# Six graph layers in 79 tiles of 128 nodes in place of 80

**Profile.** The page is one execution under the profiler, slowest core; times in us unless marked ns, Lnnn a source line. Parts: engine busy times, 40 slices in busy tenths (PEclk is TensorE's granted clock), DMA queues, the critical chain, the costliest instruction groups (busy, mean ns, idle before and its releaser), DMA issues.

```text
span 2518.4 us, 49008 instructions
## 1 busy us (share of the span) xinstructions
PE 2280.8 (91%) x11146; PEld 1853.7 (74%) x11147; DVE 1664.5 (66%) x3227; ACT 1205.1 (48%) x2591; POOL 998.0 (40%) x1135
## 2 busy tenths in 40 slices
PE   3236999999999999878999899999999999999998
PEld 2235777787887887656788688888788888887786
DVE  9866996677997777878777544444444445665454
ACT  2444565455665545989777533333333333112222
POOL 0674746554644221674654400311301310474533
PEclk9857999999999999999999999999999999999999
DMA  6474755453855453999888765644745553796653
GB/s 242 169 277 167 195 172 139 118 160 108 222 161 157 127 161 98 263 289 262 215 213 230 198 184 157 166 125 146 206 159 160 139 157 115 258 299 192 180 165 105
DMA packets 215599, 456.80 MB, mean 181 GB/s; under 512 B 29920, under 2 KB 31576, under 8 KB 210403
## 3 DMA queue, kind: packets, MB, share of 16 engines
q1 hardware_dynamic: 153042, 310.02, 36.5%
q0 software_dynamic: 62480, 145.96, 26.2%
HBM read 287.44 MB, written 168.92 MB: 181 GB/s over the span
## 4 chain that ended last, share of the span: by engine, by line
PE 63%; DVE 12%; issue 9%; DMA 6%; ACT 4%; POOL 2%; POOLq 1%; DVEq 1%; SPq 0%; ACTq 0%
PE bank L1121 18%; PE bank L1123 18%; PE bank L1122 18%; PE bank L1087 6%; PE bank L1113 3%; DMA X<-h 2%; DVE work L1800 2%; DVE work L1805 1%; DVE mvb L1448 1%; DVE work L1842 1%; DVE xlo L1789 1%; DMA X<-in_x 1%; DMA X<-h,gstage 1%; ACT work L1294 1%; ACT work L1304 1%
## 5 line engine op out<-in xcount | busy, mean ns | idle before, releaser
L1263 ACT CAST xhi<-bank 128x512 fp32r<-128x512 f32 x480 | 280.9, 585 | 659.6 <-PE bank L1087 656.8
L1842 DVE TENSOR_TENSOR work<-bank,bias 128x512 f32<-128x512 f32 x480 | 331.0, 690 | 375.8 <-PE bank L1123 365.3
L701 POOL DMA_INDIRECT G<-h,stage_i x192 | 205.4, 1070 | 619.6 <-DVE V L1903 552.3
L1789 DVE TENSOR_TENSOR xlo<-bank,xhi 128x512 fp32r<-128x512 f32 x480 | 329.5, 686 | 180.2 <-ACT xhi L1263 180.1
L1121 PE MATMUL bank<-W,xhi 128*128 128x512 f32 x960 | 404.5, 421 | 14.3 <-DVE xlo L1789 14.2
L1123 PE MATMUL bank<-W,xlo 128*128 128x512 f32 x960 | 382.9, 399 | 0.0
L1122 PE MATMUL bank<-W,xhi 128*128 128x512 f32 x960 | 382.9, 399 | 0.0
L1087 PE MATMUL bank<-ident,X 128*128 128x128 f32 x1920 | 291.4, 274 | 40.4 <-DMA X<-h 20.1
L1087 PEld LDWEIGHTS bank<-ident,X 128*128 128x128 f32 x1920 | 236.6, 141 | 118.5 <-issue 41.2
L1340 ACT CAST vhi<-bank 128x512 fp32r<-128x512 f32 x192 | 112.7, 587 | 426.6 <-PE bank L1113 426.6
L1121 PE MATMUL bank<-wspare,xhi 128*128 128x512 f32 x640 | 265.1, 414 | 8.2 <-DVE xlo L1789 8.2
(11 more groups left out here) (292 smaller groups left out, 4673.5 us busy)
## 6 DMA issues: line engine op xcount, KB each, us to landing
h<-OUT SPq DMA_DIRECT2D x400, 256.0 KB
X<-h SPq DMA_DIRECT2D x400, 256.0 KB
x<-Y SPq DMA_DIRECT2D x80, 256.0 KB, 5.2
XR<-x SPq DMA_DIRECT2D x80, 256.0 KB, 2.8
X<-in_x SPq DMA_DIRECT2D x10, 1024.0 KB, 6.9
XR<-in_x SPq DMA_DIRECT2D x10, 1024.0 KB, 6.9
h<-G SPq DMA_DIRECT2D x10, 1024.0 KB, 4.9
h<-OUT SPq DMA_DIRECT2D x10, 1024.0 KB, 4.9
```

The costliest lines, as they stand in the source:

```text
L701: pool.indirect_dma_start(out=G[:, j, :], out_offset=None, in_=H[l], in_offset=bass.IndirectOffsetOnAxis(ap=stage_i[:, j:j + 1], axis=0)). ...
L1263: nc.scalar.copy(xhi[:, j % 2, :, :].rearrange("p c k -> p (c k)"), psT[j % 2][:, :]).then_inc(xhi_ready, 1)
L1789: v.tensor_tensor(xlo[:, j % 2, :, :].rearrange("p c k -> p (c k)"), psT[j % 2][:, :], xhi[:, j % 2, :, :].bitcast(F32).rearrange("p c k - ...
L1842: v.tensor_tensor(HB[:, j % 2, :], psH[j % 2][:, :], bias[:, l, :], ALU.add).then_inc(hb_ready, 1)
```

**Starting point.**

| | before |
|---|---|
| median of 3 runs | 2525.58 us (2523.9 to 2526.74) |
| profiled execution, its own time | 2520.17 us |
| profiled execution, span | 2518.4 us |
| mean granted TensorE clock | 0.967 |
| TensorE (PE) busy | 2280.8 us (91%) |
| VectorE (DVE) busy | 1664.5 us (66%) |
| ScalarE (ACT) busy | 1205.1 us (48%) |
| GpSimd (POOL) busy | 998.0 us (40%) |
| gathers of the first neighbours (L701), one per heavy tile | 192 in six layers |
| chain of waits, by engine | PE 63%, DVE 12%, issue 9%, DMA 6% |

**Reference program.**

```python
h = relu(layernorm(x)); y = h
for i in range(3):                                   # layers 0 to 2
    agg = segment_sum(y[src], dst) * inv_cnt
    t = agg @ W_l[i].T + y @ W_r[i].T + b[i]
    y = relu(layernorm(t) * ln_g[i] + ln_b[i]) + y
x = x + y
h = relu(layernorm(x))
for l in range(3):                                   # layers 3 to 5
    neigh = segment_sum(h[src], dst) * inv_deg
    h = h @ Ws_self[l] + neigh @ Ws_neigh[l] + bs[l]
    if l != 2: h = relu(h)
out = x + h
```

**Change tried.** The node count padded to whole tiles is 79 tiles, and place 2 (`HOLE`) of the last quad is left out in every layer: no load, product or store of it. Semaphore counts keep their values, as the tile before the hole counts twice. The last tile of a layer follows on place 1, so that the two-deep buffers alternate through `parity`, which flips from layer to layer. The next layer's weights are turned in two tiles of the last quad (four batches, two a tile) in place of three, and their sum and splits are spread over three tiles in place of four. The order of the nodes is computed for the smaller total, with a few steps more on VectorE, and one more store of zeros for each layer tensor but the first is issued at the start.

```diff
+    HOLE = QUAD - 2
+    TOP = NP - P
...
+        def slots(q):
+            return [j for j in range(QUAD) if j != HOLE] if is_last(q) else list(range(QUAD))
+        def count(q, j):
+            return 2 if is_last(q) and j == HOLE - 1 else 1
+        def parity(l, q, j):
+            return (l + j + (1 if ends(q, j) else 0)) % 2
...
 TensorE, heavy_tile
-                if weights_next and j == 0:
-                    turn_next_weights(l + 1, 0)
+                if weights_next and j < HOLE:
+                    turn_next_weights(l + 1, 4 * j)
                 pe.wait_ge(xlo_ready, n + 1 + 2)
-                pe.wait_ge(hb_ready, n + 1)
-                products(acc, xhi[:, j % 2], xlo[:, j % 2], l, 0, True, False)
+                pe.wait_ge(hb_ready, n if ends(q, j) else n + 1)
+                products(acc, xhi[:, b], xlo[:, b], l, 0, True, False)
...
-                if weights_next and j < QUAD - 1:
-                    turn_next_weights(l + 1, 2 * j + 2)
+                if weights_next and j < HOLE:
+                    turn_next_weights(l + 1, 4 * j + 2)
...
-                    for j in range(QUAD):
+                    for j in slots(q):
                         heavy_tile(l, q, h, j)
...
 ScalarE, tile
-                    if turned_next and j == 0:
-                        copy_next_weights(l + 1, 0)
+                    if turned_next and j < HOLE:
+                        copy_next_weights(l + 1, 4 * j)
...
-                if weights_next and j > 1:
-                    high_next_weights(l + 1, 0, (2 * j - 4, 2 * j - 3))
+                if weights_next and not turned_next and j:
+                    high_next_weights(l + 1, 0, (0, 1) if j == 1 else (2, 3))
+                if turned_next and ends(q, j):
+                    high_next_weights(l + 1, 0, (2, 3))
...
-                if turned_next and j < QUAD - 1:
-                    copy_next_weights(l + 1, 2 * j + 2)
+                if turned_next and j < HOLE:
+                    copy_next_weights(l + 1, 4 * j + 2)
+                    if j:
+                        high_next_weights(l + 1, 0, (0, 1))
...
 VectorE, order of the nodes
-            link(v.tensor_scalar(nsm[:, 10:11], nsm[:, 4:5], -1.0, float(NP), ALU.mult, ALU.add))
+            link(v.tensor_scalar(nsm[:, 10:11], nsm[:, 4:5], -1.0, float(TOP), ALU.mult, ALU.add))
...
+            link(v.tensor_tensor(pos, pos, t0, ALU.add))
+            v.tensor_scalar(t1, pos, float(TOP), -2.0 * P, ALU.is_ge, ALU.mult)
+            link(v.tensor_scalar(t0, pos, float(TOP - P), float(P), ALU.is_ge, ALU.mult))
+            link(v.tensor_tensor(t0, t0, t1, ALU.add))
...
 VectorE, tile
-                    split_v(l, h, j)
+                    split_v(l, q, h, j)
+                    if weights_next and j == 0:
+                        sum_next_weights(l + 1)
                     complete_next(l, q, h, j)
-                    if weights_next and l + 1 < LA and j > 1:
-                        mean_next_weights(l + 1, 2 * j, 2)
+                    if weights_next and l + 1 < LA and j == 1:
+                        mean_next_weights(l + 1, 0, KC)
+                        mean_next_weights(l + 1, KC, 2)
+                    elif weights_next and l + 1 < LA and j:
+                        mean_next_weights(l + 1, KC + 2, 2)
...
-                if weights_next:
-                    if j == 0:
-                        sum_next_weights(l + 1)
-                    elif j == 1 and l + 1 < LA:
-                        mean_next_weights(l + 1, 0, KC)
-                    elif j > 1:
-                        low_next_weights(l + 1, 0, (2 * j - 4, 2 * j - 3))
+                if weights_next and j:
+                    low_next_weights(l + 1, 0, (0, 1) if j == 1 else (2, 3))
```

More of the change, by code:

```diff
@@ L35, in build_gnn @@
     K = 8
-    assert EC % LG == 0 and N < NP and NP == P * NT and E + K < FAR
+    HOLE = QUAD - 2
+    TOP = NP - P
+    assert EC % LG == 0 and N < TOP and NP == P * NT and E + K < FAR
     UNIT = 2 * P
@@ L351, in x_in @@
         def x_in(l, q, j):
-            return (x_loaded[j], 16 * ((l - 1) * NQ + q) + 16) if l else (x0_loaded[j], 16 * q + 16)
+            return (x_loaded[j], 16 * ((l - 1) * turns(j) + q) + 16) if l else (x0_loaded[j], 16 * q + 16)
         def within(value, low, high):
@@ L365, in is_last, with ends, turns, following @@
         def is_last(q):
-            return isinstance(q, int)
+            return isinstance(q, int) and q == NQ - 1
+        def slots(q):
+            return [j for j in range(QUAD) if j != HOLE] if is_last(q) else list(range(QUAD))
+        def ends(q, j):
+            return is_last(q) and j == QUAD - 1
+        def count(q, j):
+            return 2 if is_last(q) and j == HOLE - 1 else 1
+        def parity(l, q, j):
+            return (l + j + (1 if ends(q, j) else 0)) % 2
+        def turns(j):
+            return NQ - 1 if j == HOLE else NQ
+        def following(l, q, j):
+            if j < QUAD - 1:
+                return l, q, slots(q)[slots(q).index(j) + 1]
+            if not is_last(q):
+                return l, within(q + 1, 1, NQ - 1), 0
+            return (l + 1, 0, 0) if l < L - 1 else None
         def quad_before(q):
@@ L431, in _ @@
                 sp.dma_start(H[l][rows_of[l]:rows_of[l] + 1, :], zero_row[:, :]).then_inc(zero_rows, 16)
+                if l:
+                    sp.dma_start(H[l][TOP - P:TOP, :].rearrange("p (a d) -> p a d", a=2),
+                                 zeros[:, 0:D // 2].unsqueeze(1).broadcast_to([P, 2, D // 2])).then_inc(zero_rows, 16)
             with sp.Fori(0, NQ // 2 - 2) as i:
@@ L446, in load_tile @@
             def load_tile(l, q, j):
+                if j not in slots(q):
+                    return
                 n = (l * NQ + q) * QUAD + j
@@ L487, in _ @@
                     for j in range(QUAD):
-                        sp.wait_ge(out_stored[j], 16 * (l * NQ + 1))
+                        sp.wait_ge(out_stored[j], 16 * (l * turns(j) + 1))
                 def quad(q, loads=False):
@@ L513, in _ @@
                 else:
-                    with sp.Fori(1, NQ - 1) as q:
+                    with sp.Fori(1, NQ - 2) as q:
                         quad(q)
+                    quad(NQ - 2)
                 if l < L - 1:
+                    if l == 0:
+                        sp.wait_ge(x0_loaded[HOLE], 16 * NQ)
                     for j in range(QUAD):
@@ L521, in _ @@
                             store(l, NQ - 2, j + 1)
-                    for j in range(QUAD):
+                    for j in slots(NQ - 1):
                         store(l, NQ - 1, j)
@@ L525, in _ @@
                     for j in range(QUAD):
-                        sp.wait_ge(x1_stored[j], 16 * (NQ + 1))
+                        sp.wait_ge(x1_stored[j], 16 * (turns(j) + 1))
                 if l == L - 2:
+                    sp.wait_ge(y_loaded[HOLE], 16 * NQ)
                     for j in range(QUAD):
@@ L839, in gather_units @@
                     t = QUAD * q + j
-                    unit, units = units_of(pool, t)
-                    _, units_too = units_of(pool, t + 1)
-                    with pool.Fori(0, units + units_too) as k:
+                    unit, units = units_of(pool, t, 0)
+                    _, units_too = units_of(pool, t + 1, 0)
+                    with pool.Fori(0, within(units + units_too, 1, 2 * (E // UNIT + 1))) as k:
                         e = l * units_all + unit + k
@@ L866, in gather_x_again @@
                 wait_alone(pool, y_staged, n + 1)
+                if j == HOLE:
+                    wait_alone(pool, x1_ready, n + 1)
                 pool.indirect_dma_start(
@@ L973, in _ @@
                     for j in range(QUAD):
-                        pool.wait_ge(out_stored[j], 16 * (l * NQ + 1))
+                        pool.wait_ge(out_stored[j], 16 * (l * turns(j) + 1))
                 if l == LA - 1:
@@ L1083, in turn @@
                 pe.wait_ge(*x_in(l, q, j))
-                pe.wait_ge(xlo_ready, n + 1)
+                pe.wait_ge(xlo_ready, n if ends(q, j) else n + 1)
                 for c in range(KC):
-                    last = nc.tensor.transpose(psT[j % 2][:, c * P:(c + 1) * P], X[:, j, c, :], ident[:, :])
-                last.then_inc(xt_ready, 1)
+                    last = nc.tensor.transpose(psT[parity(l, q, j)][:, c * P:(c + 1) * P], X[:, j, c, :], ident[:, :])
+                last.then_inc(xt_ready, count(q, j))
             def sum_edges(l, q, h, j):
@@ L1113, in turn_v @@
                     last = nc.tensor.transpose(psVT[:, c * P:(c + 1) * P], V[:, c * P:(c + 1) * P], ident[:, :])
-                last.then_inc(v_turned, 1)
+                last.then_inc(v_turned, count(q, j))
             def products(h, hi, lo, l, m, first, final):
@@ L1129, in tile @@
                 n = (l * NQ + q) * QUAD + j
[L1130 to L1133, removed]
+                turn(*following(l, q, j))
                 pe.wait_ge(xlo_ready, n + 1 + 2)
```

(141 more changed lines are left out.)

68 lines of the change are left out of this document (33 added, 35 removed).

**Forecast.** TensorE was taken as the bound in the heavy stages. 2525.6 - 38.8 (six tiles) + 5 (weight boundaries) + 1 (order steps) = 2492.8 us, taken as 2491 us for somewhat less waiting, range 2483 to 2502.

**Effect.** New time over old: 0.9838, so faster.

The changed kernel takes 2483.92 us (median of four runs, 2480.8 to 2487.56), the kernel before 2524.74 us beside it (four runs, 2522.51 to 2526.74). The ratio is 0.9838, with a 95% interval of 0.9826 to 0.9849: faster by 1.6%, some 41 us. Each kernel was profiled once, and the profiled execution is one of its runs.

What follows compares the result with a forecast made beforehand.

Steps and rivals of the forecast that it cites:

- One heavy tile is worth 6.47 us, six of them 38.8 us: Last quad of each layer: leaving out one heavy tile saves 6.47 us of TensorE's path, 38.8 us over six.
- The next weights, prepared in three tiles, cost 1 us at each of five boundaries: Last quads preparing weights: fewer tiles share the weight steps, VectorE's 2.28 us sum precedes V; estimated 1 us waiting each.
- the pause at a layer's end keeps its length: Layer's end, while VectorE finishes the last tiles before the next product: the long pause stays unchanged, its steps being the same.
- The start is longer by 1 us for the new steps of the order: Ordering of the nodes: a few added VectorE steps cost about 1 us once.
- The strongest way to slower: Heavy nodes exceed 31 tiles (3968 nodes), four light tiles per layer turn heavy: 78 us, near 2569 us; chance one in ten.

**Why the prediction was right.**

The direction, the size and the range held: 2491 us was forecast with 2483 to 2502, and 2483.92 us measured. That the range held owes something to luck: the result lies 0.9 us above its lower end, since a gain of 9 us was missed and only partly balanced by a cost of 3 us that was missed too. The main cause is the one that was forecast. A whole heavy tile fell out of a stage in which TensorE has no idle time: with the tile left out and the old order kept the kernel took 2493.17 us against 2521.86 us beside it, 1.2% or some 30 us less, and with 24 matmuls per layer put back alone into the changed kernel it took 2513.53 us, some 32 us of the gain given back by the ratios.

**One heavy tile is worth 6.47 us, six of them 38.8 us.** Right. The stretch from the 29th turn of V to the next layer shrank by 6.49, 6.39, 6.43, 6.43 and 6.47 us in layers 0 to 4. In layer 5 it shrank by 4.90 us, and by 6.46 us in the kernel that keeps the old order. A second kernel with the new order, the one with the stores of zeros issued later, gives 4.9 us as well, so the new order seems to cost some 1.5 us at the very end; why stays open. By the traces the six tiles came to 37.1 us.

**The next weights, prepared in three tiles, cost 1 us at each of five boundaries.** Right in sum, 5 us by the traces, and wrong in place. In the last quads themselves nothing was lost. The cost came behind them, at the ends of layers 0, 1 and 2. There the next layer's first product now follows its first turn after 15.43, 15.54 and 17.07 us, where it took 13.49, 13.47 and 16.09 us before; at the other two boundaries it takes 8.1 us in both kernels. The two other kernels in which nothing but the order or the place of the zeros differs from the changed one show the same to 0.1 us. With the new order alone and the old weight schedule the times are those of before, so the cost is the schedule's. The step that failed is the one that said the pause at a layer's end keeps its length. ScalarE's timeline at the end of layer 1 shows why. In the kernel before:

```profile
980.48 1.32 ACT L1214 ACTIVATE W<-W_full,wneg 128x512 fp32r<-128x512 f32 x2
982.23 0.59 ACT L1263 CAST xhi<-bank 128x512 fp32r<-128x512 f32 x1 [0.43 <-PE bank L1087]
```

And from the chain of waits there, the turn and the first product of layer 2 (the turn's own record starts at 981.59 us; the chain counts it from where the matmul before it ends):

```profile
981.75 0.45 PE bank L1087 x4
...
995.06 0.79 PE bank L1121
```

In the changed kernel:

```profile
962.01 0.62 ACT L1307 COPY XR<-X 128x512 f32<-128x512 f32 x1 [1.88 <-DVE OUT L1856]
...
966.55 0.63 ACT L1342 ACTIVATE work<-work 128x512 f32<-128x512 f32 x1 [1.06 <-DVE work L1885]
...
967.57 1.32 ACT L1250 ACTIVATE W<-W_full,wneg 128x512 fp32r<-128x512 f32 x2
968.80 0.56 ACT L1300 CAST xhi<-bank 128x512 fp32r<-128x512 f32 x1
```

Before, ScalarE stood idle for 0.43 us ahead of `xhi` of the next layer's first tile and began it right behind TensorE's turn. Now it has no idle time there, and `xhi` begins at 968.80 us although that tile's turn began at 966.20 us and takes some 0.45 us. From the turn to `xhi` it is 0.64, 0.63 and 1.04 us at the three boundaries before and 2.49, 2.60 and 1.90 us after. From `xhi` to the first product it is 12.85, 12.84 and 15.05 us before, 12.94, 12.94 and 15.17 us after. So the pause grew by ScalarE's lateness and by little else. The kernel with the 24 matmuls put back bears this out: there TensorE reaches the turn later, ScalarE is late by less (2.08, 2.14 and 1.02 us), and the first product comes at 15.03, 15.09 and 16.21 us. What made ScalarE late is read from the timeline alone: ahead of its steps on `XR` and `work`, which belong to the tiles before, it waited for VectorE, 1.88 and 1.06 us, and VectorE has the next weights' sum ahead of V in this quad. No run moved that sum by itself, so this last link is argued and not shown.

**The start is longer by 1 us for the new steps of the order.** The steps themselves were sized well, 1.3 and 1.7 us in two kernels, but the start grew by 4.3 us. The missing 2.9 us are the five added stores of zeros, which the prediction passed over. They stood in SyncE's queue ahead of the third load of x; with them issued later, the first turn of layer 0 came at 217.15 us in place of 220.07 us. This is a reading of the traces: the difference in time between the two kernels, 2483.92 and 2479.98 us in separate sessions, is within their noise.

**What was missed is the second cause, worth 9 us.** The prediction took the new order as a bookkeeping step. But it moves the heavy nodes down by 128 places, and those with a second neighbour, whose row GpSimd adds by a gather of its own (a gather-add), which stand first among them, then end in the second heavy quad; before, some reached into the third. Gather-adds work on whole quads, so one round of four fell out of each layer, 24 in all. With the new order alone in the kernel before, it took 2514.26 us, 0.35% or some 9 us less than the kernel before beside it. By the traces, these gather-adds had held TensorE up in layer 0, where GpSimd also gathers rows and tables. What TensorE waited for between 380 and 470 us, in the kernel before (us in total, times, longest):

```profile
PE bank L1113 <- DVE V L1903: 6.7, 2, 4.7
```

In the changed kernel:

```profile
PE bank L1154 <- DVE V L1944: 2.1, 1, 2.1
```

All six kernels fall on the same two sides: 6.7 and 6.8 us with the old order, 2.1 us in each of the four with the new one. Layer 0's first 28 heavy tiles take 191.40 and 193.08 us with the old order and 183.7 to 184.6 us with the new one.

The name before the numbers is VectorE's V, but VectorE itself waits there. What it stood idle for ahead of V in the same stretch of the kernel before (us, times):

```profile
  POOLq L960: 9.1, 2
  POOLq L939: 5.1, 2
```

In the changed kernel:

```profile
  POOLq L980: 5.5, 2
```

These lines are GpSimd's, and there it tells that a gathered sum is complete. In layers 3 and 4 the same gather-adds cost nothing: their first 28 heavy tiles are within 0.01 us of before. In layer 2 those tiles take 185.0 and 185.1 us with the old order and 182.7 to 182.9 us with the new one. The runs show that the order gave the 9 us; that it did so through the gather-adds is read from the traces, since no run took these away and kept the order.

So the -38.8 us is confirmed (38.7 us by the trace of the kernel that keeps the old order, 37.1 us by that of the changed kernel), -9 us was left out, and the added stores took 3 us that were not counted. The forecast of 2491 us is 7 us too high mainly for the order's gain.

**The strongest way to slower** was that the heavy nodes don't fit into 31 tiles, which would have made four light tiles a layer heavy. They fit: `vhi`, the high part of V, was made 186 times, 31 per layer.

**What to carry to other kernels.**

In a stage where one engine's row is full and the distance between two like events is constant, that distance is the price of a unit of work, and it can be multiplied (6.47 us forecast, 6.39 to 6.49 us measured at five layers' ends); the rest of the forecast is in the stages around it. Where data is padded or sorted into blocks that are worked on as a whole, look which blocks change their contents when the padding goes: here one more block lost a round of gathers, and gave a fifth of the gain. When a transfer is added to a queue, look at the load behind it, even if nothing waits for the new transfer: here five stores put off one load by 4.1 us and the first turn by some 3 us.

**What the runs showed of the hardware.**

At the start of layer 2 the products run at half the pace. In the changed kernel TensorE stands idle for 2.42 us up to 972.57 us, runs four transposes and twelve products, and stands idle for 3.74 us more up to 981.74 us. Its row there, and the row of engines with the granted clock (the third number from the end):

```profile
981.74 0.80 PE L1162 MATMUL bank<-W,xhi 128*128 128x512 f32 x1 [3.74 <-DVE xlo L1829]
...
981.70:986.50 4.80, 4.76 (x11) 3.79 (x12) 1.34 (x3) 1.02 (x3) 2.85 (x4) 0.50 0.58 134
988.00:990.00 2.00, 2.00 (x10) 1.64 (x9) 1.78 (x3) 1.76 (x5) 1.87 (x2) 1.00 0.68 122
```

From the chain of waits of the same kernel:

```profile
981.74 0.80 PE bank L1162
982.54 0.43 PE bank L1163
982.96 0.43 PE bank L1164
983.39 0.43 PE bank L1162
```

In the heavy stages, at a granted clock of 1.00, the same products follow each other in 0.23 us; here the granted clock is 0.50, the lower of the two levels, 1.2 GHz in place of 2.4 GHz, and gives 0.43 us. By the Trainium skill, page "TensorE: Matmul & The Clock Gate", section "Wait — 56ns, not 53.3ns?", matmuls of 512 columns start 426.7 ns apart cold (at the lower level) and 215.7 ns warm (at the upper). The cold number agrees with this trace. The warm one doesn't: the 24 matmuls put back took 0.232 us each at a granted clock of 1.00, and for this kernel the measured number holds.
